# Kept rows fetched by index instead of picked by one-hot products, and new orders of the instruction lists

### What does this kernel compute?

```python
q = split_heads(x @ q_w + q_b); k = ...; v = ...            # 8 heads of 16
q_norm = jnp.sum(q * q, axis=-1)
_, top_idx = jax.lax.top_k(q_norm, k_top)                   # k_top = 150 of 750
mask = jnp.zeros((B, H, L), bool).at[bi, hi, top_idx].set(True)
q = q * mask[..., None]
probs = jax.nn.softmax(jnp.einsum('bhld,bhmd->bhlm', q, k) * scale, axis=-1)
attn = jnp.einsum('bhlm,bhmd->bhld', probs, v)              # then @ o_w + o_b
h1 = _layernorm(x + attn_out); h2 = _layernorm(h1 + ffn(h1)) # then conv, relu, pooling to 375 tokens
```

### What does the change do?

The search also takes the indices of its maxima (`max_index`), joins and turns them, and keeps them as integers (rows of x in DRAM) and as floats. Twelve indirect transfers per clip fetch the kept rows of x (100 rows of 512 bytes each); TensorE turns them in twelve transposes, ScalarE copies them out of PSUM, and four products with wq give the kept queries, with the bias q_b added. The all-token query projection, the copy of it, the `pick` matrices, the gather products and the ranks' way through DRAM go away. `spread` is made by twelve comparisons of a float32 iota of 750 with one index each. The lists of TensorE, ScalarE and VectorE are put in a new order (TensorE's is shown whole, VectorE's in part).

```diff
+        def join_found(dve, ids, joined, done):
+            dve.tensor_copy(joined[:, 0:KTOP], ids[:, 0:KTOP]).then_inc(done, 1)
+            dve.tensor_copy(joined[:, KTOP:2 * KTOP - QC], ids[:, 0:KTOP - QC]).then_inc(done, 1)
+        def place_found(dve, g, bank, step, done):
+            n = GC * NP
+            at = slice(n * g, n * g + n)
+            turned = ps[0:QC, bank, 0:NM * 128].rearrange("p (m q s) -> p m q s", m=NM, s=2)
+            dve.tensor_copy(ids_f[:, 0, at], turned[:, 0, :, 0]).then_inc(step, 1)
+            dve.tensor_copy(ids_f[:, 2, at], turned[:, 2, :, 1]).then_inc(step, 1)
+            dve.tensor_scalar(ids_f[:, 1, at], turned[:, 1, :, 0], half_mask[0:QC, 1, 0, 0:1], None, ALU.mult).then_inc(step, 1)
+            dve.wait_ge(step, 3)
+            dve.scalar_tensor_tensor(out=ids_f[:, 1, at], in0=turned[:, 1, :, 1], scalar=half_mask[0:QC, 1, 0, 1:2],
+                                     in1=ids_f[:, 1, at], op0=ALU.mult, op1=ALU.add).then_inc(step, 1)
+            dve.wait_ge(step, 4)
+            base = clip_base[:, GC * g:GC * g + GC, :].rearrange("p b j -> p (b j)")
+            dve.tensor_tensor(ids_u[:, :, at], ids_f[:, :, at], base[:, None, :].broadcast_to([QC, NM, n]), ALU.add)\
+               .then_inc(done, 1)
...
+                def index(i):
+                    dve.wait_ge(s_m[0], i + 1)
+                    dve.max_index(found[:, 8 * i:8 * i + 8], top8[:, :], work[:, :]).then_inc(s_f[0], 1)
                 def remove(i):
-                    dve.wait_ge(s_m[0], i + 1)
                     dve.match_replace(work[:, :], top8[:, :], work[:, :], -1.0).then_inc(s_r[0], 1)
-                for i in range(FULL):
+                for i in range(ROUNDS):
                     find(i)
-                    remove(i)
-                find(FULL)
-                dve.wait_ge(s_m[0], FULL + 1)
-                dve.memset(top8[:, KTOP % 8:8], -1.0).then_inc(s_m[0], 1)
-                dve.wait_ge(s_m[0], FULL + 2)
-                dve.match_replace(work[:, :], top8[:, :], work[:, :], -1.0).then_inc(s_r[0], 1)
-                dve.wait_ge(s_r[0], FULL + 1)
-                dve.tensor_scalar(mask[:, :], work[:, :], 0.0, None, ALU.is_lt).then_inc(s_k[0], 1)
-                dve.wait_ge(s_k[0], 1)
-                dve.tensor_tensor_scan(count[:, :], mask[:, :], mask[:, :], 0.0, ALU.add, ALU.max).then_inc(s_k[0], 1)
-                dve.wait_ge(s_k[0], 2)
-                dve.tensor_tensor(rank[:, :], count[:, :], mask[:, :], ALU.mult).then_inc(s_k[0], 1)
-                dve.wait_ge(s_k[0], 3)
-                dve.tensor_copy(rank16[:, :], rank[:, :]).then_inc(s_p16, 1)
+                    index(i)
+                    if i < ROUNDS - 1:
+                        remove(i)
+                dve.wait_ge(s_f[0], ROUNDS)
+                join_found(dve, found[:, :], found2[:, :], s_k[0])
+                dve.wait_ge(s_t, 1)
+                place_found(dve, 0, 0, s_i[0], s_tc)
+                dve.wait_ge(s_tc, 1)
...
-            def picks(a):
-                pool.wait_ge(sA["place_ready"], a + 1)
+            def gather_rows(a):
+                pool.wait_ge(sA["rows_known"], a + 1)
                 if later(a):
-                    pool.wait_ge(sA["gathered"], a)
+                    pool.wait_ge(sA["kept_turned"], 2 * a)
                 if not isinstance(a, int):
                     pool.sem_inc(sA["pool_seen"], 1)
-                for c in range(NL):
-                    for h in range(H):
-                        last = pool.tensor_scalar(pick[:, c, KTOP * h:KTOP * h + KTOP], kept_iota[0:LC, :],
-                                                  place[:, c, h:h + 1], None, ALU.is_equal)
-                    last.then_inc(sA["pick_ready"], 1)
+                for j in range(NP):
+                    for m in range(NM):
+                        pool.indirect_dma_start(out=xk[:, j, m, :], out_offset=None, in_=x_rows,
+                                                in_offset=bass.IndirectOffsetOnAxis(ap=now_u[:, m, j:j + 1], axis=0),
+                                                bounds_check=B * L - 1, oob_is_err=False).then_inc(sA["kept_loaded"], 16)
...
-            def queries_values(a):
+            def kept_rows(a, half):
+                if half == 0:
+                    pe.wait_ge(sA["kept_loaded"], 16 * NP * NM * (a + 1))
+                    pe.wait_ge(sA["xt_ready"], a + 1)
+                else:
+                    pe.wait_ge(sA["kept_copied"], 2 * a + 1)
+                for k in range(2):
+                    for m in range(NM):
+                        last = pe.transpose(ps[:, k, QC * m:QC * m + QC], xk[:, 2 * half + k, m, :], ident[0:QC, 0:QC])
+                last.then_inc(sA["kept_turned"], 1)
+            def values(a):
                 pe.wait_ge(sA["mean_ready"], a + 1)
+                pe.wait_ge(sA["kt_ready"], a + 1)
                 flat = xc[:, :, :].rearrange("p n l -> p (n l)")
                 for c in range(NL):
-                    if c == 4:
-                        pe.wait_ge(sA["kt_ready"], a + 1)
-                    last = pe.matmul(ps[0:LC, c // 2, 256 * (c % 2):256 * (c % 2) + 256],
-                                     flat[:, LC * c:LC * c + LC], wqv[:, :], start=True, stop=True)
-                last.then_inc(sA["qv_done"], 1)
-                pe.matmul(ps[:, 3, 0:1], wq, xmean[:, 0:1], start=True, stop=True)
-                pe.matmul(ps[:, 3, 1:2], wv, xmean[:, 0:1], start=True, stop=True).then_inc(sA["means_done"], 1)
+                    last = pe.matmul(ps[0:LC, 2 + c // 4, 128 * (c % 4):128 * (c % 4) + 128],
+                                     flat[:, LC * c:LC * c + LC], wv, start=True, stop=True)
+                last.then_inc(sA["v_done"], 1)
+            def queries(a):
+                pe.wait_ge(sA["kept_copied"], 2 * a + 2)
+                pe.wait_ge(sA["mean_ready"], a + 1)
+                pe.matmul(ps[:, 1, 0:1], wv, xmean[:, 0:1], start=True, stop=True).then_inc(sA["means_done"], 1)
+                for j in range(NP):
+                    last = pe.matmul(ps[32 * j:32 * j + 32, 0, 0:PQ], wq[:, 32 * j:32 * j + 32], xk_t[:, j, :],
+                                     start=True, stop=True, skip_group_check=True)
+                last.then_inc(sA["q_done"], 1)
             def mean_out(a):
                 pe.wait_ge(sA["mv_ready"], a + 1)
-                pe.wait_ge(sA["qb_ready"], a + 1)
-                pe.matmul(ps[:, 3, 2:3], wo[:, :], mv[:, 0:1], start=True, stop=True).then_inc(sA["mo_done"], 1)
-            def gather(a):
-                pe.wait_ge(sA["q_ready"], a + 1)
-                pe.wait_ge(sA["v_ready"], a + 1)
-                for c in range(NL):
-                    pe.wait_ge(sA["pick_ready"], NL * a + c + 1 if later(a) else NL)
-                    for j in range(NP):
-                        last = pe.matmul(ps[32 * j:32 * j + 32, 0, 0:PQ], qtok[:, c, 32 * j:32 * j + 32],
-                                         pick[:, c, PQ * j:PQ * j + PQ], start=(c == 0), stop=(c == NL - 1),
-                                         skip_group_check=True)
-                last.then_inc(sA["gathered"], 1)
+                pe.matmul(ps[:, 1, 2:3], wo[:, :], mv[:, 0:1], start=True, stop=True).then_inc(sA["mo_done"], 1)
...
                 if Y: turn_own(c - 1)
+                if A: kept_rows(a, 0)
+                if A: keys(a)
+                if Bb: center1(b)
                 if C: c_center(c, 0)
-                if A: keys(a)
-                if A: queries_values(a)
-                if Bb: center1(b)
+                if A: kept_rows(a, 1)
+                if C: c_variance(c, 0)
                 if Y: all_experts(c - 1, 0)
+                if A: values(a)
+                if Bb: variance(b, 1)
+                if A: queries(a)
                 if A: mean_out(a)
-                if C: c_variance(c, 0)
-                if A: gather(a)
-                if Bb: variance(b, 1)
                 if Z: slots_step(1)
                 if A: scores(a, 0)
                 if C: project(c)
                 if Y: all_experts(c - 1, 1)
+                if Bb: widen(b, 0)
                 if A: scores(a, 1)
-                if Bb: widen(b, 0)
                 if C: c_widen(c, 0)
                 if Y: all_experts(c - 1, 2)
                 if Z: slots_step(1)
+                if Bb: widen(b, 1)
                 if A: scores(a, 2)
+                if Z: slots_step(1)
                 if C: c_widen(c, 1)
                 if Y: all_experts(c - 1, 3)
-                if Z: slots_step(1)
-                if Bb: widen(b, 1)
+                if Bb: widen(b, 2)
                 if A: scores(a, 3)
-                if Bb: widen(b, 2)
                 if Z: slots_step(1)
                 if C: time_steps(c)
                 if Y: all_experts(c - 1, 4)
                 if Z: slots_step(1)
+                if A: scores(a, 4)
                 if Bb: widen(b, 3)
-                if A: scores(a, 4)
+                if A: scores(a, 5)
```

(190 more changed lines are left out.)

170 lines of the change are left out of this document (63 added, 107 removed).

### What does the profiler show before the change?

How to read it: one execution, slowest core, us unless ns; L and a number is a source line. 1 busy time by engine, 2 the same in 40 slices (tenths; PEclk the granted TensorE clock), 3 DMA queues, 4 the chain that set the end, 5 groups by cost and what they waited for, 6 DMA issues and landing times.

```text
span 2533.4 us, 46757 instructions
## 1 busy us (share of the span) xinstructions
PE 2202.2 (87%) x16830; PEld 1269.0 (50%) x16830; DVE 1720.4 (68%) x3462; ACT 1232.2 (49%) x1850; POOL 1568.3 (62%) x1834
## 2 busy tenths in 40 slices
PE   8757999999999999999999999999999999997863
PEld 5424555555555555555555555555555555554542
DVE  1676677777676677777777777667777777764553
ACT  6413555555545555555555554555555555554320
POOL 2156676666666667677766666666767776621657
PEclk9869999999999999999999999999999999999977
DMA  9205511111111110111111111111011111113442
GB/s 215 68 18 145 165 45 44 44 44 44 44 44 44 44 32 25 29 42 42 42 41 41 41 41 40 40 39 31 22 25 38 39 39 39 39 33 69 111 93 47
DMA packets 139156, 134.72 MB, mean 53 GB/s; under 512 B 16829, under 2 KB 133929, under 8 KB 137190
## 3 DMA queue, kind: packets, MB, share of 16 engines
q1 hardware_dynamic: 123494, 123.43, 19.4%
q0 software_dynamic: 15616, 10.69, 1.6%
HBM read 100.91 MB, written 42.07 MB: 56 GB/s over the span
## 4 chain that ended last, share of the span: by engine, by line
PE 46%; DVE 30%; ACT 9%; issue 7%; POOL 2%; DMA 1%; DVEq 0%; POOLq 0%; SPq 0%
DVE nmax L1590 10%; PE ps L1013 6%; PE ps L926 4%; PE ps L879 4%; PE ps L945 4%; PE ps L861 3%; PE ps L914 3%; PE ps L1007 3%; PE ps L894 2%; PE ps L989 2%; PE ps L1080 2%; PE ps L980 2%; PE ps L955 2%; ACT probt L1279 2%; PE ps L852 2%
## 5 line engine op out<-in xcount | busy, mean ns | idle before, releaser
L768 POOL TENSOR_SCALAR pick<-kept_iota,place 125x150 f32<-125x150 f32 x1488 | 1259.9, 865 | 106.0 <-PE ps L879 106.0
L798 POOL DMA_INDIRECT slots<-rows,slot x90 | 120.8, 1342 | 539.9 <-DVE slot L1865 471.4
L1590 DVE TENSOR_REDUCE nmax<-ps 100x4 f32<-100x1500 f32 x192 | 328.6, 1711 | 46.6 <-PE ps L894 46.6
L1279 ACT ACTIVATE probt<-ps 125x1200 f32<-125x1200 f32 x192 | 224.0, 1167 | 124.8 <-PE ps L917 120.4
L989 PE MATMUL ps<-cen,f1w 128*128 128x375 f32 x512 | 192.8, 498 | 23.0 <-DVE cen L1654 21.0
L894 PE MATMUL ps<-kt,bq 32*100 32x375 f32 x1536 | 173.5, 521 | 43.1 <-DVE nmax L1590 42.5
L1319 ACT ACTIVATE ff<-ps,vec 128x750 f32<-128x750 f32 x128 | 112.9, 882 | 147.5 <-PE ps L989 147.3
L827 POOL DMA_INDIRECT out<-pick,xc x128 | 130.1, 1016 | 82.8 <-DVE pick L1893 46.7
L998 PE MATMUL ps<-ff,f2c 128*128 128x375 f32 x512 | 171.7, 477 | 0.0
L914 PE MATMUL ps<-bq,kt 32*125 32x300 f32 x1536 | 158.2, 473 | 11.7 <-ACT probt L1279 10.6
L989 PEld LDWEIGHTS ps<-cen,f1w 128*128 128x128 f32 x512 | 89.7, 190 | 119.4 <-DVE cen L1654 41.5
(11 more groups left out here) (312 smaller groups left out, 4545.9 us busy)
## 6 DMA issues: line engine op xcount, KB each, us to landing
spread<-place_scratch SPq DMA_DIRECT2D x64, 585.9 KB
spread<-place_scratch SPq DMA_DIRECT2D x64, 293.0 KB
slots<-empty SPq DMA_DIRECT2D x8, 1950.0 KB, 21.8
probt<-slots SPq DMA_DIRECT2D x16, 975.0 KB
p_xin<-in_x SPq DMA_DIRECT2D x32, 336.0 KB
xin<-in_x SPq DMA_DIRECT2D x32, 336.0 KB
out<-rows SPq DMA_DIRECT2D x32, 187.5 KB
out<-pick,xc POOLq DMA_INDIRECT x128
```

What stands on the lines that cost most here:

```text
L768: last = pool.tensor_scalar(pick[:, c, KTOP * h:KTOP * h + KTOP], kept_iota[0:LC, :], place[:, c, h:h + 1], None, ALU.is_equal)
L1279: act.activation(probt[:, c, :, :], ps[0:LC, 0:NP, 0:PQ], ACT.Exp).then_inc(sA["prob_ready"], 1)
L1590: dve.tensor_reduce(nmax[:, n, m, :], ps[0:QC, 0:NP, 0:LH], AX.X, ALU.max, negate=True)\
```

### How fast was the old version?

| | before |
|---|---|
| median of 3 runs | 2543.53 us (2534.05 to 2544.21) |
| the profiled execution | 2535.23 us |
| its span | 2533.4 us |
| busy PE / DVE / ACT / POOL | 2202.2 / 1720.4 / 1232.2 / 1568.3 us |
| `pick` on POOL (L768) | 1488 instructions, 1259.9 us, 865 ns each |
| an indirect transfer issued by POOL (L798) | 90 instructions, 1342 ns each |
| chain that ended last | PE 46%, DVE 30%, ACT 9%, issue 7%, POOL 2% |

### What was expected?

TensorE was taken to bound the turns: some 30 turns, from 68.5 to about 64 us, give back 135 us and the head adds 20, so 2543.5 - 135 + 20, about 2430 us (2375 to 2495, 8 chances in 10).

### Did it help?

Change in run time: -1.0%.

The changed kernel takes 2514.27 us (median of 4 runs, 2511.68 to 2517.43) against 2540.89 us for the kernel before beside it: a ratio of 0.9899, 95% interval 0.9886 to 0.9912. That is 1% faster, where some 4.5% was forecast. Its profiled execution took 2514.14 us with a span of 2512.0 us.

A forecast was written before the change was run, and what follows sets the result against it.

The forecast's parts named there:

- the new order fills 3 of the 5.9 us that TensorE stood idle in a turn: Steady turn: convolution under the attention's small VectorE steps and dense products between waits fill 3 of 5.9 idle us.
- TensorE's saving: Steady turn: gather products (3.17 us) and about 1.3 us of projection leave, transposes and query products come; net 1.7 us less.
- The transposes: TensorE, each turn: twelve added transposes cost 2.2 us, at the 0.55 us of three like them.
- VectorE's added comparisons: Each turn: twelve float32 comparisons of at most 672 ns replace three of 1024 ns, 3 to 5 us more, within 19 us slack.
- The head: Start of the kernel: longer search and first transfers, less first picks and what set-up hides; 20 us net added.
- The prologue's longer search: Head: nineteen search rounds each gain an index instruction of about 0.86 us, about 17 us, partly hidden under set-up.
- the first fetch: Head: the first clip waits some 15 us for its transfers, while the 7.42 us of first picks goes.
- the index instructions of the late search: Turns 0 and 1: the late search adds up to 17 us, counted within the head's 20 us net.
- The tail: End of the kernel, after the last turns: the prediction gave it no term.
- The other side named, 2660 us: VectorE's extra 5 us per turn lands between scores, row maxima hold TensorE, order fills nothing: about 2660 us; slower 0.07.

### Why was the prediction wrong?

The direction was right and the size was not: forecast 2430 us (2375 to 2495), measured 2514.27 us against 2540.89 us before.

**The step that failed: the new order fills 3 of the 5.9 us that TensorE stood idle in a turn.** It filled none. The idle time is 6.5 us after (66.13 us of turn less 59.63 us busy). The order did do what it was read to do: with the convolution behind the attention, TensorE's waits for the attention's result, for the parts that it is spread from and for the spread heads (0.5, 0.3 and 0.9 us in a turn of before) are gone. But the new lists laid other short chains bare: the row maxima hold the scores for 1.3 us a turn instead of 0.9, the kept queries hold them for 0.5, the gated activation of the state-space block holds a product for 0.7 and a square of its normalisation for 0.3. I counted the gaps that a list closes and not those it opens, which is to be done on all three engines' lists at once.

**The main cause of the measured outcome.** The new order filled none of TensorE's idle time, so a steady turn fell only by the 3.0 us of work that was taken away less 0.6 us of new idle time, from 68.53 to 66.13 us, 3.5%; and the two ends of the kernel took back 47 of the 68 us that 29 turns gave. The turn's gain is not that of one half. With the new lists alone, on the old gather, the turn is 70.37 us and the kernel 3.1% slower; with the fetch alone, in the old lists, 68.01 us and 0.6% slower; with both 66.13 us:

| steady turn, us (TensorE busy) | lists of before | new lists |
|---|---|---|
| picks and gather | 68.53 (62.61) | 70.37 (62.67) |
| rows fetched by index | 68.01 (60.01) | 66.13 (59.63) |

The fetch takes 2.6 to 3.0 us of work off TensorE, but what is left is a row of short steps, transposes, a copy, transposes, a copy, projection, that wait for one another. In the old lists TensorE waits 2.4 us a turn for the keys' copy, the kept rows' copy and the mean. Under the new lists, which have other products between the steps, none of these three waits is left. The fetch is worth 4.24 us a turn under the new lists and 0.52 us under the old. The new lists without the fetch close some gaps and open larger ones: TensorE's idle time is 7.7 us a turn there. Each mixed kernel had one placement of the pieces, so the table holds for these placements; that the products between the steps make the whole difference is argued from the waits, not tried by itself.

**TensorE's saving.** Forecast 1.7 us a turn, measured 3.0. The transposes cost 1.36 us, not 2.2: six in a row take 0.68 us where the three that the estimate came from took 0.55 us, so the cost does not grow with their number. The values and the queries, the gather and the transposes sum to 2.2 us; for the other 0.8 us no piece was isolated.

**VectorE's added comparisons.** Forecast 3 to 5 us more per turn in slack, measured 4.2 us, and making only a quarter of them leaves the turn at 66.14 us: right for the new lists. The Trainium skill (VectorE: DVE Perf Modes, "What auto-detection actually checks") says that an instruction with one source takes the fastest mode only if every tensor is 16-bit and source and destination lie in SBUF in suitable shapes. The trace agrees in direction: 1024 ns for 3000 bf16 elements in place, 606 ns for 750 read as float32, 0.34 against 0.81 ns an element. The two also differ in length, so how much of this is the mode is not shown.

**The head.** Forecast 20 us, measured 33.4. Three pieces. The prologue's longer search cost little: it ran beside the weights' set-up, where VectorE had idled for 11.9 us, and the first fetch is issued 3.7 us later than the first picks were. The first clip's scores come 15 us later all the same, mostly by the first fetch, 22.8 us from the first issue at 110.88 us to the transposes at 133.65 us, where some 15 us had been forecast. A piece of the same size was missed: the index instructions of the late search were counted, but not its place. The new list of VectorE moves six of its rounds behind the head rows of the first turn, where nine now run one after the other in the open at 2.9 us each. With the six put back ahead, the third attention came 15.4 us earlier, the head was 18.0 us longer than before, and the kernel took 2501.46 us, 0.987 of the kernel before. TensorE's granted clock is also lower in the head, 0.82 from 13 to 350 us against 0.88 from 13 to 320 us in the kernel before; what that adds was not separated.

**The tail.** Forecast nothing, measured +13.7 us. The new lists alone have it too (with the old gather +15.9 us), and the fetch alone, in the old lists, has not (-2.3 us), so the lists cause it. In the last full turn the routing's rows now stand behind the convolution and the heads' products: from the attention to those rows it is 16.1 us instead of 10.4, and the expert slots are loaded behind them. That accounts for some 6 us by the chains; the rest was not isolated.

**The other side named, 2660 us.** It joined comparisons that hold the turn by way of the row maxima, and an order that fills nothing. The second half was true. The first was not: the row maxima do hold TensorE longer, but as long with a quarter of the comparisons, which leaves the turn at 66.14 us.

### What carries over to other kernels?

An order of instruction lists is tuned to the durations of its pieces: when a piece is replaced, take the old order and the new one each with and without it, since neither half here was a gain alone. Count the gaps that a new list opens as well as those it closes, on every engine. Walk the first and last turns separately: one-off work that hid under a phase, as the late search did, can be laid bare by a move that helps the other thirty turns.

### What was not expected of the hardware?

The granted clock could take back what was saved. With the fetch in the old lists, 4 of 29 turns took 70.3 us instead of 68.0, each the ninth after the last; when less VectorE work made the usual turn 0.5 us shorter, 11 of 29 turns took 69.2 to 69.8 us, two to four turns apart. In one such turn TensorE had been busy for 7.41 of 9.68 us, then ran at a granted clock of 0.58 for 3.9 us, and a variance product took 2.71 us instead of 1.37. But the usual turn just before had the same 7.41 of 9.68 us and went on at 1.00, so what the engine did in that stretch does not settle which turn is hit, and no run here does. With the new lists the corresponding stretch of 9.54 us has 8.97 us of work, no steady turn is long in this way, and the turn that was read runs at a granted clock of 1.00. The Trainium skill (TensorE: Matmul & The Clock Gate, "HAM oscillation — how this bites in real kernels") says that waits between a kernel's bursts of products can make the clock fall again and again. The rows above agree for the long turns and not for the usual ones; here the waits were short ones for ScalarE and VectorE, of 1.0 us at most.

An indirect transfer of 100 rows holds GpSimd for 1.07 us in the median of 384 and for 1.6 us or less in all but 29, which took up to 2.41 us. The last of the first twelve landed 7.4 us after its issue, while the stores that empty the slots ran beside it, four of them issued over 17.1 us. Whether those stores delayed it was not tried. The Trainium skill (DMA: Bandwidth & Descriptors, "Anatomy of one DMA — SWDGE (gpsimd) path") puts the fixed cost of a transfer issued by GpSimd at about 2.0 us; the median landing of the experts' scatter, 2.4 us, is near that, and the first fetch is far above it.
